# A DLRM tower on one core: fourteen of a pass's 62 quads computed with batch rows on partitions and summed by ScalarE

## The chip, the cores and the metric

The kernel runs on one core of a Trainium2 chip. Its time is that of the device, in microseconds: the median of three runs, 435.21 us (435.0 to 435.69). The engines are TensorE (PE; PEld is its weight load), VectorE (DVE), ScalarE (ACT), GpSimd (POOL) and SyncE (SP). All data is fp32.

## The reference

1024 examples, 32 fields, one embedding of 64 numbers per field, looked up by id. For each of the 496 pairs of fields a 64x64 matrix of its own gives one number per example, `pij`. They pass through a linear layer of 256, and then two layers with relu and one output:

```python
e = jnp.stack([tbl_f[ids[:, f]] for f in range(32)], axis=1)   # 1024 x 32 x 64
p, q = e[:, rows, :], e[:, cols, :]                            # 496 pairs
pij = jnp.einsum('bpe,dpe,bpd->bp', p, kernel, q)
h = jnp.concatenate([pij @ W.T + b, dense_ctx], axis=1)        # 256 + 16
h = jnp.maximum(h @ W_top1 + b_top1, 0.0)
h = jnp.maximum(h @ W_top2 + b_top2, 0.0)
y = h @ W_top3
```

(The first line is shortened; the reference writes out 32 tables.)

## The kernel before, in words

**Passes and blocks.** The batch is cut into five passes of 128, 256, 256, 256 and 128 rows (`PASS_ROWS`). A block is a pair of fields, 128 numbers; a pass has 16. GpSimd gathers each field of each tile of 128 rows by an indirect DMA (L382), 256 in all, into one of `GSLOTS` buffers `gathered`, and waits before it reuses one until the block in it has been transposed. Blocks must be in `xt` with the numbers on partitions and the examples on the free axis. In the first two passes TensorE transposes them into `tp` (L401) and ScalarE stores them (L570, `xt<-tp`); these "events" stand at places that a planner picks (`event_places`). In the later passes VectorE transposes squares of 32x32 (`turn`, L553), SyncE writes the squares to DRAM in four DMAs (`move_out`, L335) and reads them back in the order that is wanted (`move_in`, L344). The planner puts a turn before a product at least six steps ahead of its need.

**Steps.** A step holds four pairs: its centre field of block n is multiplied with the two fields of block m (`kres` holds the matrices), for both halves h of the 128 partitions. Two steps make a quad, a pass has 124 steps. A macro step (`MACROS`) is as many steps as fill 512 columns: four in a pass of 128 rows, two in one of 256; so there are 31 or 62 in a pass, 248 in all, numbered from 0. For each, TensorE makes products in one of three PSUM buffers `t_ps` (L430), VectorE multiplies them by the other factor into one of eight buffers `prod` (L535), and TensorE adds over the partitions with a 0/1 matrix `sel` of 32 columns (`sum_over_e`, L448): each matmul puts two rows of `pij` into the accumulator `acc`, and a quarter of `pij`, 16 quads, is complete in it before ScalarE stores it (`pij<-acc`). Sums go in groups of up to four macro steps, three steps behind. A few steps ("Y", "Z") need fields in other places; ScalarE copies them into `mixed` (`mix`, seven copies, four times a pass), six steps ahead of use where it can.

**Order.** Each engine has one queue in program order. SyncE's goes, for each block, `move_out(b)` and then `move_in(b - 1)`, with the dense inputs between passes. Behind the passes come the layers: `w_eff`, the product of W and W_top1 made at the start, is applied to `pij` (L475), ScalarE finishes (L627).

## Time and profile before

| | us |
|---|---|
| median of three runs | 435.21 |
| the profiled execution | 434.91 |
| its span | 433.1 |
| TensorE busy | 414.0 (96%) |
| VectorE busy | 304.9 (70%) |
| GpSimd busy | 243.0 (56%) |
| ScalarE busy | 82.7 (19%) |

Of the profiled execution 1.8 us lie outside the span. Passes begin near 21, 75, 168, 254 and 340 us, and the layers at 385. In the slices of the page a digit is the busy share in tenths; in the stage table the numbers in brackets are instructions that start there. A matmul of fp32 appears as two instructions in the trace. In a timeline the bracket says how long the engine had been idle and what ended that; a merged row "x7" covers seven instructions. "issue" is a wait for nothing that the profile shows.

### The profile page before, as it was taken

The numbers are of one execution on the slowest core, as the hardware profiler recorded it, in microseconds if no ns is written. First come the engines' busy times: TensorE is split into PE (matmuls) and PEld (weight loads), VectorE is DVE, ScalarE is ACT, GpSimd is POOL, SyncE is SP. The second block draws the span as 40 slices with busy tenths as digits, with TensorE's granted clock in tenths as the row PEclk, the third lists the DMA queues.
The fourth block names the chain that finished last, engine by engine and source line by source line (L and its number), as shares of the span: only waits on it lengthen the run. The fifth ranks groups of instructions, "written<-read, shape, count | busy, mean of one in ns | idle before, by whom it ended". The sixth has DMA issues, their size and how long they took to land.

```text
span 433.1 us, 11854 instructions
## 1 busy us (share of the span) xinstructions
PE 414.0 (96%) x5140; PEld 297.0 (69%) x5140; DVE 304.9 (70%) x319; ACT 82.7 (19%) x199; POOL 243.0 (56%) x260
## 2 busy tenths in 40 slices
PE   5579999989999999899999999999999999999997
PEld 3348999656777766677777667777776799965442
DVE  0127777777878898879889998889999888850000
ACT  1232305130030032112000603030005011201222
POOL 5777777777777777777777777777770000000000
PEclk9889999999999999999999999999999999999999
DMA  6897111111112333434334433344342100000000
GB/s 193 302 316 267 28 30 31 26 24 30 28 25 41 77 76 77 81 74 86 75 76 82 88 74 77 78 81 93 79 77 56 35 5 4 3 2 2 0 0 1
DMA packets 64246, 30.35 MB, mean 70 GB/s; under 512 B 50913, under 2 KB 57905, under 8 KB 64194
## 3 DMA queue, kind: packets, MB, share of 16 engines
q1 hardware_dynamic: 55458, 20.14, 18.4%
q0 software_dynamic: 8192, 8.40, 9.9%
q10 hardware_dynamic: 544, 1.05, 0.7%
q8 instruction: 40, 0.66, 0.6%
q14 instruction: 12, 0.10, 0.1%
HBM read 24.32 MB, written 5.25 MB: 68 GB/s over the span
## 4 chain that ended last, share of the span: by engine, by line
PE 90%; DMA 2%; POOL 2%; issue 2%; DVE 2%; ACT 1%; SPq 1%; ACTq 0%; DVEq 0%
PE t_ps L430 51%; PE acc L448 26%; PE t_ps L475 10%; POOL gathered L382 2%; PE tp L401 2%; DMA gathered<-tbl_dram,idx 1%; PE tp L406 1%; DVE prod L535 1%; SPq L335 1%; DMA idx<-ids_dram 1%; ACT xt L570 1%; DMA xt<-squares_dram 1%; PE t_ps L504 0%; DVE b_fold L544 0%; ACT w_eff L570 0%
## 5 line engine op out<-in xcount | busy, mean ns | idle before, releaser
L535 DVE TENSOR_TENSOR prod<-t_ps,xt 128x1024 f32<-128x1024 f32 (+1 forms) x248 | 272.1, 1144 | 73.9 <-PE t_ps L430 69.5
L382 POOL DMA_INDIRECT gathered<-tbl_dram,idx x256 | 242.8, 948 | 81.0 <-issue 76.5
L430 PE MATMUL t_ps<-xt,kres 64*128 64x256 f32 (+1 forms) x2480 | 237.3, 342 | 6.1 <-ACT xt L570 3.8
L430 PEld LDWEIGHTS t_ps<-xt,kres 64*128 64x128 f32 x2480 | 197.7, 188 | 45.4 <-issue 23.8
L448 PE MATMUL acc<-prod,sel 128*32 128x256 f32 (+1 forms) x2480 | 120.7, 339 | 0.0
L448 PEld LDWEIGHTS acc<-prod,sel 128*32 128x32 f32 x2480 | 69.6, 110 | 42.0 <-issue 8.7
L570 ACT ACTIVATE mixed<-xt 64x256 f32<-64x256 f32 (+2 forms) x140 | 55.4, 395 | 33.0 <-DMA xt<-squares_dram 26.0
L570 ACT ACTIVATE pij<-acc 128x256 f32<-128x256 f32 (+1 forms) x20 | 6.8, 341 | 200.9 <-PE acc L448 200.9
L475 PE MATMUL t_ps<-pij,w_eff 128*128 128x512 f32 x64 | 28.0, 595 | 0.0
L535 DVE TENSOR_TENSOR prod<-t_ps,mixed 128x1024 f32<-128x1024 f32 (+1 forms) x20 | 20.1, 1003 | 7.5 <-PE t_ps L430 4.0
L475 PEld LDWEIGHTS t_ps<-pij,w_eff 128*128 128x128 f32 x64 | 12.0, 190 | 14.7 <-issue 14.5
L570 ACT ACTIVATE xt<-tp 128x128 f32<-128x128 f32 (+2 forms) x20 | 8.5, 426 | 56.2 <-PE tp L401 56.2
L553 DVE STREAM_TRANSPOSE turned<-gathered 128x256 f32<-128x256 f32 (+1 forms) x48 | 18.6, 387 | 0.0
L401 PE MATMUL tp<-ident,gathered 128*128 128x128 f32 x48 | 9.7, 298 | 4.6 <-ACT w_eff L570 2.8
L475 PE MATMUL t_ps<-kres,w_sb 128*128 128x512 f32 x32 | 13.9, 592 | 0.0
L401 PEld LDWEIGHTS tp<-ident,gathered 128*128 128x128 f32 x48 | 5.3, 141 | 12.4 <-ACT w_eff L570 6.7
L475 PEld LDWEIGHTS t_ps<-kres,w_sb 128*128 128x128 f32 x32 | 6.1, 190 | 7.7 <-issue 7.7
L627 ACT ACTIVATE kres<-t_ps,b_eff 128x512 f32<-128x512 f32 x8 | 5.5, 687 | 28.5 <-PE t_ps L475 28.5
L406 PE MATMUL tp<-pij 128*128 128x512 f32 x16 | 10.1, 764 | 0.4 <-ACT xt L570 0.4
L393 PE MATMUL acc<-ident 128*128 128x128 f32 x12 | 2.9, 434 | 5.1 <-DMA ident<-ident_dram 5.1
L406 PEld LDWEIGHTS tp<-pij 128*128 128x128 f32 x16 | 3.6, 250 | 3.6 <-issue 3.0
L393 PEld LDWEIGHTS acc<-ident 128*128 128x128 f32 x12 | 2.6, 329 | 5.1 <-DMA ident<-ident_dram 5.1
(13 smaller groups left out, 12.7 us busy)
## 6 DMA issues: line engine op xcount, KB each, us to landing
kres<-kres_dram SPq DMA_DIRECT2D x9, 768.0 KB, 6.2
gathered<-tbl_dram,idx POOLq DMA_INDIRECT x256
squares_dram<-turned SPq DMA_DIRECT2D x128, 32.0 KB
xt<-squares_dram SPq DMA_DIRECT2D x32, 128.0 KB
squares_dram<-turned SPq DMA_DIRECT2D x64, 16.0 KB
xt<-squares_dram SPq DMA_DIRECT2D x16, 64.0 KB
pij<-w_pair_dram ACTq DMA_DIRECT2D x1, 512.0 KB, 4.1
pij<-w_dram ACTq DMA_DIRECT2D x1, 512.0 KB, 5.2
```

Of the source, the lines that this page charges most:

```text
L335: sp.dma_start(squares[b % YSLOTS, :, :, 0:k, q, :].rearrange("k r t c -> r t k c"), turned[32 * q:32 * q + 32, b % YSLOTS, 0:k, :].rearra ...
L382: pool.indirect_dma_start(out=gathered[b % GSLOTS][:, t, DIM * half:DIM * (half + 1)], out_offset=None, in_=tables[f], in_offset=bass.Indi ...
L393: pe.matmul(acc[:, 0:P], ident[:], ident[:], start=True, stop=True)
L401: mm = pe.transpose(tp[:, at:at + P], gathered[b % GSLOTS][:, t, :], ident[:])
L406: mm = pe.matmul(tp[:], wp_sb[:, c, P * what:P * (what + 1)], w1_sb[:, c, :], start=(c == 0), stop=(c == 1))
L430: mm = pe.matmul(t_ps[:, i % TBUFS, h, s * rows:(s + 1) * rows], kres[64 * h:64 * h + 64, (first + s) * P:(first + s + 1) * P], xt[64 * h: ...
L448: mm = pe.matmul(acc[32 * col:32 * col + 32, 0:rows], sel[:, 30 - 2 * c:62 - 2 * c], prod[:, i % PRODS, h, s * rows:(s + 1) * rows], start ...
L475: mm = pe.matmul(banks[n % len(banks)], w, x, start=(k == 0), stop=(k == len(terms) - 1))
L535: last = nc.vector.tensor_tensor(to[:, :, s:s + at, :], t[:, :, s:s + at, :], factors(i, s, at), ALU.mult)
L553: nc.vector.transpose(turned[:, b % YSLOTS, 0:k, :].rearrange("p t n -> p (t n)"), gathered[b % GSLOTS][:, 0:k, :].rearrange("p t n -> p ( ...
L570: return nc.scalar.activation(dst, src, ACT.Copy)
L627: nc.scalar.activation(dst, banks[n % len(banks)], ACT.Relu, bias=bias).then_inc(act_done, 1)
```

## The change

Of the 62 quads of a pass, fourteen, namely all steps with n of at least 2 and m of 0 or 1 (the first four fields), become kind "B". For them TensorE takes a tile of 128 examples of `xt` as the stationary side and 256 columns of `kres` as the moving one, so that the product has examples on partitions. VectorE multiplies it by the block as gathered (`xb`, which now keeps blocks 0 and 1 of two passes) into one of two buffers `bprod`. ScalarE adds up each run of 64 columns by an activation with `accum_out`, 16 per macro step and at most four behind each macro step of its program (`B_RATE`), into a column of `b_sums`. At the end of a pass four matmuls a tile turn `b_sums` into `acc`, with the identity between zeros (`wide`) as moving side. "B" macro steps are seven bunches of four steps, put between the others at `B_PLACES`; their rows form most of the last quarter of `pij`. `gathered` has seven buffers instead of eight, mixing is placed four steps ahead instead of six, and in passes of 256 rows `move_in(b)` stands right behind `move_out(b)`.

```diff
...
+B_FIRST = 2
+B_PLACES = (0, 3, 6, 9, 12, 16, 20)
+B_FIELDS = 4
 def steps_of_a_pass():
-    steps = []
+    steps, b_steps = [], []
     def extra(kind, w):
         a = 8 * w
...
     for n in range(1, BLOCKS):
         for m in range(n - n % 2):
-            steps.append(("R", m, n, (2 * n, (2 * m, 2 * m + 1)), (2 * n + 1, (2 * m, 2 * m + 1))))
+            other = n >= B_FIRST and 2 * m < B_FIELDS
+            (b_steps if other else steps).append(
+                ("B" if other else "R", m, n, (2 * n, (2 * m, 2 * m + 1)), (2 * n + 1, (2 * m, 2 * m + 1))))
         if n % 8 == 7:
             steps += [extra("X", n // 4 - 1), extra("X", n // 4)]
         if n % 4 == 0:
             steps += [extra("Y", n // 4 - 1), extra("Z", n // 4 - 1)]
-    return steps + [extra("Y", 3), extra("Z", 3)]
-STEPS = steps_of_a_pass()
+    steps += [extra("Y", 3), extra("Z", 3)]
+    assert len(b_steps) == 4 * len(B_PLACES)
+    out, quads = [], []
+    for u in range(len(steps) // 4 + 1):
+        for b, place in enumerate(B_PLACES):
+            if place == u:
+                out += b_steps[4 * b:4 * b + 4]
+                quads += [len(steps) // 2 + 2 * b, len(steps) // 2 + 2 * b + 1]
+        out += steps[4 * u:4 * u + 4]
+        quads += [2 * u, 2 * u + 1][:len(steps[4 * u:4 * u + 4]) // 2]
+    return out, quads
+STEPS, QUADS = steps_of_a_pass()
 NSTEPS = len(STEPS)
-assert NSTEPS == FIELDS * (FIELDS - 1) // 8
+assert NSTEPS == FIELDS * (FIELDS - 1) // 8 and sorted(QUADS) == list(range(NSTEPS // 2))
 MACROS = [(p, s, HALF // PASS_ROWS[p]) for p in range(NPASS) for s in range(0, NSTEPS, HALF // PASS_ROWS[p])]
...
+def is_b(i):
+    return STEPS[MACROS[i][1]][0] == "B"
+B_MACROS = [i for i in range(NM) if is_b(i)]
+B_NUMBER = {i: b for b, i in enumerate(B_MACROS)}
+SUM_MACROS = [i for i in range(NM) if not is_b(i)]
+SUM_NUMBER = {i: n for n, i in enumerate(SUM_MACROS)}
+BPRODS = 2
 def quarter_of(i):
     p, s, _ = MACROS[i]
-    return p, s // Q_STEPS
+    return p, QUADS[s // 2] // Q_QUADS
...
     out = []
-    for _, members in itertools.groupby(range(NM), quarter_of):
+    for key, members in itertools.groupby(SUM_MACROS, quarter_of):
         members = list(members)
         n = -(-len(members) // GROUP)
         cuts = [len(members) * k // n for k in range(n + 1)]
-        out += [members[a:b] for a, b in zip(cuts, cuts[1:])]
+        out += [(key, members[a:b]) for a, b in zip(cuts, cuts[1:])]
+        if key[1] == QUARTERS - 2 and quarter_of(SUM_MACROS[-1])[1] == key[1]:
+            out.append(((key[0], QUARTERS - 1), []))
...
+SUMS_AT = [members[-1] + LAG if members else last_macro(p) + LAG + 1 for (p, _), members in zip(GROUP_QUARTERS, GROUPS)]
+SUMS_BEHIND = {at: g for g, at in enumerate(SUMS_AT) if at < NM}
...
 NB = NPASS * BLOCKS
-GSLOTS = 8
+GSLOTS = 7
+B_BLOCKS = B_FIELDS // 2
+def slot_of(b):
+    p, n = b // BLOCKS, b % BLOCKS
+    if n < B_BLOCKS:
+        return GSLOTS + B_BLOCKS * (p % 2) + n
+    return (p * (BLOCKS - B_BLOCKS) + n - B_BLOCKS) % GSLOTS
+SLOT = [slot_of(b) for b in range(NB)]
...
         MIX_USES.append((p, w, uses[0], uses[-1]))
 MIX_AT = {}
 for n, (p, w, first, _) in enumerate(MIX_USES):
-    at = max(first - (6 if p else 1), PLACE[p * BLOCKS + 4 * w + 3], MIX_USES[n - 2][3] + 1 if n > 1 else 0)
+    at = max(first - (4 if p else 1), PLACE[p * BLOCKS + 4 * w + 3], MIX_USES[n - 2][3] + 1 if n > 1 else 0)
     assert at <= first
     MIX_AT.setdefault(at, []).append(n)
+B_RATE = 4
+B_PARTS_AT, parts = {}, []
+for i in range(NM):
+    B_PARTS_AT[i], parts = parts[:B_RATE], parts[B_RATE:]
+    parts += [(i, part) for part in range(16 if is_b(i) else 0)]
+assert not parts
...
         kres = sb("kres", [P, NSTEPS * P])
         prod = sb("prod", [P, PRODS, 2, 512])
         gathered = [sb(f"gathered{i}", [P, 2, P]) for i in range(GSLOTS)]
+        xb = sb("xb", [P, 2, 2, B_BLOCKS, P])
+        bprod = sb("bprod", [P, BPRODS, 2, 512])
+        b_sums = sb("b_sums", [P, 2, 2, P])
         turned = sb("turned", [P, YSLOTS, 2, P])
         mixed = sb("mixed", [P, 2, 2, 2, max(PASS_ROWS)])
         pij = sb("pij", [P, QUARTERS, BATCH])
...
                     sp.dma_start(free_rows(pij, g)[:, rows],
                                  dense_t[FREE_ROWS * g:FREE_ROWS * (g + 1), rows]).then_inc(dense_in[p], 16)
             for b in range(TURNED, NB):
                 move_out(b)
-                if b > TURNED:
-                    move_in(b - 1)
-                if (b - 1) % BLOCKS == BLOCKS - 1:
-                    load_dense((b - 1) // BLOCKS - 1)
+                behind = int(tiles_in(b) == 1)
+                if b - behind >= TURNED and tiles_in(b - behind) == tiles_in(b):
+                    move_in(b - behind)
+                if b % BLOCKS == 0 and b // BLOCKS >= 2:
+                    load_dense(b // BLOCKS - 2)
             move_in(NB - 1)
             for p in range(NPASS - 2, NPASS):
                 load_dense(p)
...
-                if GSLOTS <= b < GSLOTS + TURNED:
-                    pool.wait_ge(tp_filled, EVENT_OF[b - GSLOTS] + 1)
-                elif b >= GSLOTS + TURNED:
-                    pool.wait_ge(turned_ready, TURN_OF[b - GSLOTS] + 1)
+                a = BEFORE_IN_SLOT[b]
+                if a is not None:
+                    if a < TURNED:
+                        pool.wait_ge(tp_filled, EVENT_OF[a] + 1)
+                    else:
+                        pool.wait_ge(turned_ready, TURN_OF[a] + 1)
+                    if n < B_BLOCKS:
+                        last = max(i for i in B_MACROS if MACROS[i][0] == a // BLOCKS)
+                        pool.wait_ge(prod_ready, last + 1)
...
                         pe.wait_ge(tp_stored, EVENT_OF[b] + 1)
                 if i >= TBUFS:
                     pe.wait_ge(prod_ready, i - TBUFS + 1)
-                for s in range(k):
+                for j in range(2 if is_b(i) else 0):
+                    s, at = (first, P * j) if k == 2 else (first + 2 * j, 0)
+                    for h in range(2):
+                        mm = pe.matmul(t_ps[:, i % TBUFS, h, 256 * j:256 * (j + 1)],
+                                       xt[64 * h:64 * h + 64, STEPS[s][2], XT_AT[p] + at:XT_AT[p] + at + P],
+                                       kres[64 * h:64 * h + 64, s * P:(s + 2) * P], start=True, stop=True)
+                for s in range(0 if is_b(i) else k):
                     for h in range(2):
                         centre = STEPS[first + s][3 + h][0]
                         mm = pe.matmul(t_ps[:, i % TBUFS, h, s * rows:(s + 1) * rows],
...
-                if g and quarter_of(GROUPS[g - 1][0]) != (p, q):
+                if g and GROUP_QUARTERS[g - 1] != (p, q):
                     pe.wait_ge(pij_ready, p * QUARTERS + q)
-                pe.wait_ge(prod_ready, GROUPS[g][-1] + 1)
+                if GROUPS[g]:
+                    pe.wait_ge(prod_ready, GROUPS[g][-1] + 1)
                 for i in GROUPS[g]:
                     _, first, k = MACROS[i]
                     for s in range(k):
-                        c = (first + s) // 2 % 16
+                        c = QUADS[(first + s) // 2] % Q_QUADS
                         for h in range(2):
                             col = 2 * ((first + s) % 2) + h
                             mm = pe.matmul(acc[32 * col:32 * col + 32, 0:rows], sel[:, 30 - 2 * c:62 - 2 * c],
-                                           prod[:, i % PRODS, h, s * rows:(s + 1) * rows],
-                                           start=(c == 0), stop=(c == 15 or first + s >= NSTEPS - 2))
+                                           prod[:, SUM_NUMBER[i] % PRODS, h, s * rows:(s + 1) * rows],
+                                           start=(c == 0), stop=(c == Q_QUADS - 1))
+                if g in QUARTER_END and q == QUARTERS - 1:
+                    pe.wait_ge(b_summed, b_macros_until(p))
+                    tiles = rows // P
+                    for t in range(tiles):
+                        for col in range(4):
+                            mm = pe.matmul(acc[32 * col:32 * col + 32, 0:rows], b_sums[:, p % 2, t, 32 * col:32 * col + 32],
+                                           wide[:, P * (1 - t):P * (1 - t) + rows],
+                                           start=(t == 0 and not GROUPS[g]), stop=(t == tiles - 1))
...
-                _, first, k = MACROS[i]
+                p, first, k = MACROS[i]
+                if is_b(i):
+                    if i == min(b for b in B_MACROS if MACROS[b][0] == p):
+                        for b in range(p * BLOCKS, p * BLOCKS + B_BLOCKS):
+                            dve.wait_ge(block_in[SLOT[b]], landed(b))
+                    dve.wait_ge(t_ready, i + 1)
+                    n = B_NUMBER[i]
+                    if n >= BPRODS:
+                        dve.wait_ge(b_summed, n - BPRODS + 1)
+                    to, t = (x.rearrange("p h (j c) -> p (h j) c", j=k // 2)
+                             for x in (bprod[:, n % BPRODS, :, :], t_ps[:, i % TBUFS, :, :]))
+                    nc.vector.tensor_tensor(to, t, factors(i, 0, k), ALU.mult).then_inc(prod_ready, 1)
+                    return
...
-                if i >= PRODS:
-                    dve.wait_ge(summed, GROUP_OF[i - PRODS] + 1)
+                n = SUM_NUMBER[i]
+                if n >= PRODS:
+                    dve.wait_ge(summed, GROUP_OF[SUM_MACROS[n - PRODS]] + 1)
...
+                if b % BLOCKS < B_BLOCKS:
+                    for t in range(k):
+                        last = nc.vector.transpose(turned[:, b % YSLOTS, t, :], block_tile(b)[:, t, :])
+                else:
+                    last = nc.vector.transpose(turned[:, b % YSLOTS, 0:k, :].rearrange("p t n -> p (t n)"),
+                                               block_tile(b)[:, 0:k, :].rearrange("p t n -> p (t n)"))
+                last.then_inc(turned_ready, 1)
+            for x in (wide[:, 0:P], wide[:, 2 * P:], b_sums[:]):
+                nc.vector.memset(x, 0.0).then_inc(b_sums_clear, 1)
...
+            def sum_b(i, part):
+                p, first, k = MACROS[i]
+                n = B_NUMBER[i]
+                h, j, m, half = part // 8, part // 4 % 2, part // 2 % 2, part % 2
+                s, t = (first + m, j) if k == 2 else (first + 2 * j + m, 0)
+                row = pij_row(s, h, half) % P
+                if n == 0 and part == 0:
+                    act.wait_ge(b_sums_clear, 3)
+                if part == 0:
+                    act.wait_ge(prod_ready, i + 1)
+                x = bprod[:, n % BPRODS, h, 256 * j + 128 * m + 64 * half:256 * j + 128 * m + 64 * half + 64]
+                last = nc.scalar.activation(x, x, ACT.Copy, accum_out=b_sums[:, p % 2, t, row:row + 1])
+                if part == 15:
+                    last.then_inc(b_summed, 1)
...
+                    sum_b(b, part)
             count = [0]
...
```

ScalarE in the third pass, before: copies to `mixed` and a store of `pij`.

```order
L570 ACTIVATE pij<-acc 128x256 [waits summed]
L570 ACTIVATE mixed<-xt 64x256 [waits moved2,moved1,moved3,moved0,prod_ready]
L570 ACTIVATE mixed<-xt 64x256 x3
L570 ACTIVATE mixed<-xt 64x512
L570 ACTIVATE mixed<-xt 64x256 x2
L570 ACTIVATE pij<-acc 128x256 [waits summed]
L570 ACTIVATE mixed<-xt 64x256 [waits moved2,moved1,moved3,moved0,prod_ready]
```

The same place in the changed program:

```order
L748 ACTIVATE bprod,b_sums<-bprod 128x64 x11
L697 ACTIVATE pij<-acc 128x256 [waits summed]
L748 ACTIVATE bprod,b_sums<-bprod 128x64 x4
L748 ACTIVATE bprod,b_sums<-bprod 128x64 [waits prod_ready]
L748 ACTIVATE bprod,b_sums<-bprod 128x64 x15
L748 ACTIVATE bprod,b_sums<-bprod 128x64 [waits prod_ready]
L748 ACTIVATE bprod,b_sums<-bprod 128x64 x15
L748 ACTIVATE bprod,b_sums<-bprod 128x64 [waits prod_ready]
L748 ACTIVATE bprod,b_sums<-bprod 128x64 x3
L697 ACTIVATE mixed<-xt 64x256 [waits moved2,moved1,moved3,moved0,prod_ready]
L697 ACTIVATE mixed<-xt 64x256 x3
```

Between the same two kinds of rows now stand the sums, sixteen to a wait for a product.

TensorE in the second pass, before: a group of sums (`acc<-prod,sel`, sixteen or twelve matmuls) behind each four or three products of four matmuls.

```order
L448 MATMUL acc<-prod,sel 32x256 [waits prod_ready]
L448 MATMUL acc<-prod,sel 32x256 x15
L430 MATMUL t_ps<-xt,kres 128x256 [waits prod_ready]
L430 MATMUL t_ps<-xt,kres 128x256 x3
L430 MATMUL t_ps<-xt,kres 128x256 [waits prod_ready]
L430 MATMUL t_ps<-xt,kres 128x256 x3
L430 MATMUL t_ps<-xt,kres 128x256 [waits prod_ready,tp_stored]
L430 MATMUL t_ps<-xt,kres 128x256 x3
L448 MATMUL acc<-prod,sel 32x256 [waits prod_ready,pij_ready]
L448 MATMUL acc<-prod,sel 32x256 x11
```

In the changed program, two products of the new kind (`t_ps<-kres,xt`) between two others, and the next group of sums:

```order
L524 MATMUL t_ps<-xt,kres 128x256 [waits prod_ready]
L524 MATMUL t_ps<-xt,kres 128x256 x3
L518 MATMUL t_ps<-kres,xt 128x256 [waits prod_ready]
L518 MATMUL t_ps<-kres,xt 128x256 x3
L518 MATMUL t_ps<-kres,xt 128x256 [waits prod_ready,tp_stored]
L518 MATMUL t_ps<-kres,xt 128x256 x3
L524 MATMUL t_ps<-xt,kres 128x256 [waits prod_ready]
L524 MATMUL t_ps<-xt,kres 128x256 x3
L543 MATMUL acc<-prod,sel 32x256 [waits prod_ready]
L543 MATMUL acc<-prod,sel 32x256 x15
```

A group is now behind four or six products, of which two are of the new kind every eight or ten steps. Near the start of the next pass stand the new rows, eight matmuls:

```order
L524 MATMUL t_ps<-xt,kres 128x256 [waits prod_ready]
L524 MATMUL t_ps<-xt,kres 128x256 x3
L551 MATMUL acc<-wide,b_sums 32x256 [waits b_summed,pij_ready]
L551 MATMUL acc<-wide,b_sums 32x256 x7
```

They wait for ScalarE's last sums of the pass, and the products of the next pass are queued behind them.

SyncE in the third pass, before: the way in of a block behind the way out of the next, whose slot has the next number.

```order
L344 DMA xt<-squares_dram 128x256 [waits out_moved2]
L335 DMA squares_dram<-turned 64x4x32 [waits moved0,turned_ready]
L335 DMA squares_dram<-turned 64x4x32 x3
L344 DMA xt<-squares_dram 128x256 [waits out_moved3]
L335 DMA squares_dram<-turned 64x4x32 [waits moved1,turned_ready]
L335 DMA squares_dram<-turned 64x4x32 x3
L344 DMA xt<-squares_dram 128x256 [waits out_moved0]
```

In the changed program:

```order
L424 DMA xt<-squares_dram 128x256 [waits out_moved3]
L415 DMA squares_dram<-turned 64x4x32 [waits moved0,turned_ready]
L415 DMA squares_dram<-turned 64x4x32 x3
L424 DMA xt<-squares_dram 128x256 [waits out_moved0]
L415 DMA squares_dram<-turned 64x4x32 [waits moved1,turned_ready]
L415 DMA squares_dram<-turned 64x4x32 x3
L424 DMA xt<-squares_dram 128x256 [waits out_moved1]
```

Each way in now waits for the slot that the four rows ahead of it have filled.

## Rows read from the trace of the kernel before

**Rows 1.** The page, busy times and 40 slices.
```profile
PE 414.0 (96%) x5140; PEld 297.0 (69%) x5140; DVE 304.9 (70%) x319; ACT 82.7 (19%) x199; POOL 243.0 (56%) x260
...
PE   5579999989999999899999999999999999999997
...
PEclk9889999999999999999999999999999999999999
```
**Rows 2.** Busy time of each engine by stage, core 0.
```profile
core 0: us, PE busy (x) PEld busy (x) DVE busy (x) ACT busy (x) POOL busy (x), PEclk, DMA share, GB/s
...
168.00:254.00 86.00, 84.74 (x986) 60.01 (x982) 76.48 (x78) 13.88 (x32) 64.98 (x70) 1.00 0.40 78
254.00:340.00 86.00, 86.00 (x1002) 61.13 (x994) 78.20 (x88) 13.04 (x32) 53.15 (x57) 1.00 0.38 77
21.00:385.00 364.00, 357.04 (x4932) 270.44 (x4933) 302.28 (x315) 69.33 (x177) 229.48 (x243) 0.99 0.31 69
```
**Rows 3.** Waits of the whole span.
```profile
DVE prod L535 <- PE t_ps L430: 73.5, 60, 19.3
...
ACT mixed L570 <- DMA xt<-squares_dram: 26.0, 5, 9.2
...
PE t_ps L430 <- ACT xt L570: 3.8, 7, 0.7
```
**Rows 4.** Timeline of TensorE in pass 1: start, length, instruction, count.
```profile
99.67 1.93 PE L448 MATMUL acc<-prod,sel 128*32 128x256 f32 x32
101.53 3.72 PE L430 MATMUL t_ps<-xt,kres 64*128 64x256 f32 x32
105.19 1.93 PE L448 MATMUL acc<-prod,sel 128*32 128x256 f32 x32
```
**Rows 5.** The chain that ended last, pass 4: start, length.
```profile
355.02 1.89 PE acc L448 x64
356.90 3.77 PE t_ps L430 x64
```
**Rows 6.** Groups of ScalarE by shape.
```profile
L570 ACT ACTIVATE mixed<-xt 64x256 f32<-64x256 f32 x80 | 33.1, 414 | 32.4 <-DMA xt<-squares_dram 26.0 <-DVE prod L535 5.4
L570 ACT ACTIVATE mixed<-xt 64x128 f32<-64x128 f32 x48 | 14.7, 306 | 0.5
```
**Rows 7.** Timelines of ScalarE at 153 us, whole and in pieces.
```profile
153.10 0.38 ACT L570 ACTIVATE pij<-acc 128x256 f32<-128x256 f32 x1 [21.69 <-PE acc L448]
153.38 3.18 ACT L570 ACTIVATE mixed<-xt 64x256 f32<-64x256 f32 x7
...
153.38 0.40 ACT L570 ACTIVATE mixed<-xt 64x256 f32<-64x256 f32 x1
...
153.79 0.84 ACT L570 ACTIVATE mixed<-xt 64x256 f32<-64x256 f32 x2
```
**Rows 8.** Groups of VectorE by shape, and three products at 256 us.
```profile
L553 DVE STREAM_TRANSPOSE turned<-gathered 128x256 f32<-128x256 f32 x32 | 13.8, 433 | 0.0
...
L553 DVE STREAM_TRANSPOSE turned<-gathered 128x128 f32<-128x128 f32 x16 | 4.7, 296 | 0.0
...
256.56 3.48 DVE L535 TENSOR_TENSOR prod<-t_ps,xt 128x1024 f32<-128x1024 f32 x3
```
**Rows 9.** Timelines: two gathers, then the way of one block to TensorE.
```profile
162.21 0.95 POOL L382 DMA_INDIRECT gathered<-tbl_dram,idx  x1 [0.31 <-issue]
163.46 0.94 POOL L382 DMA_INDIRECT gathered<-tbl_dram,idx  x1 [0.30 <-issue]
...
171.57 0.43 DVE L553 STREAM_TRANSPOSE turned<-gathered 128x256 f32<-128x256 f32 x1
172.03 2.53 SPq L335 DMA_DIRECT2D squares_dram<-turned  x4
...
179.85 0.59 SPq L344 DMA_DIRECT2D xt<-squares_dram  x1
...
182.10 1.14 PE L430 MATMUL t_ps<-xt,kres 64*128 64x256 f32 x8 [1.26 <-DMA xt<-squares_dram]
```
**Rows 10.** Timeline of TensorE: the transposes of blocks (1,6) and (1,7).
```profile
86.41 0.66 PE L401 MATMUL tp<-ident,gathered 128*128 128x128 f32 x4
```

## What the change does to the time, forecast from these rows

> **What bounds the kernel now.** I read the 40 slices first, then a table of the span by stage, then the waits, then the timeline at three places. From the fourth slice to the end TensorE is busy in at least nine tenths of nearly every slice, at a granted clock of nine tenths or more, 1.00 by stage [rows 1, 2]. By stage it is busy 84.74 of 86 us in the third pass and 86.00 of 86 in the fourth [rows 2]. Those two stages also show who comes next: VectorE 76.5 and 78.2 us, ScalarE 13.9 and 13.0. TensorE's longest kind of wait behind the start is 3.8 us in all, for stored blocks, while VectorE waited 73.5 us for TensorE [rows 3]. So within the passes the sum of TensorE's instructions is the time, and whatever leaves that queue leaves the span, until something else is late. GpSimd is such a something: its gathers stand 0.30 us apart at "issue", and nothing else in between: 1.25 us from one start to the next (162.21 to 163.46), 256 times [rows 9].
>
> A macro step is 512 columns for both halves. In a pass of 256 rows four products and one group of sums repeat every 105.19 - 99.67 = 5.52 us: the sums take 101.53 - 99.67 = 1.86, the products 3.66 [rows 4]. In a pass of 128 rows a group of sums of four is 1.88 (356.90 - 355.02) and four products are 3.77 [rows 5].
>
> **TensorE.** Of the 62 macro steps of a 256-row pass 14 lose their sums: 14 x 1.86/4 = 6.5 us less. Eight matmuls of 256 columns (the turned sums) come back; a group of 16 such takes 1.86, so +0.93. Net -5.6, three passes: -16.7. In a 128-row pass 7 of 31: 7 x 1.88/4 = 3.3 less, four matmuls of 128 columns more, 1.88 x 4/32 = 0.24: -3.05, two passes: -6.1. TensorE's sum is 22.8 us shorter. The products of the other kind have the same number of matmuls of 64 rows and 256 columns, only with the roles of xt and kres changed; I take 0.915 a macro step as in [rows 4], and in 128-row passes 4 of 256 columns stand for 8 of 128 (0.943 to 0.915, 14 times, -0.4). If exchanging roles cost anything it would be a load of weights of the same 64x128 shape; bounds 0 and a tenth of 56 x 0.915 = 5 us. A pass would then be 85.6 - 5.6 = 80 us, if TensorE alone counted.
>
> **VectorE.** It does one product per macro step as before, three in 3.48 us, 1.16 each [rows 8]. It was busy 78.2 us in a stage of 86 and now has 80 for it: still below, but at 98%, so small shifts no longer disappear. I allow 0.5 us a pass. The two turned blocks of a pass that are now done in two pieces add 2 x (2 x 0.296 - 0.433) = 0.3 us [rows 8]. Three memsets at the start lie in front of the first product, where VectorE is idle.
>
> **ScalarE, the disputed price.** 56 macro steps x 16 = 896 new activations of 128x64, each with a sum of its row as second output. The trace has no such form. From below: 64x128 takes 0.306 and 64x256 0.414 [rows 6], so 0.84 ns a column and 0.25 us for 64 columns; and a full-height pij copy of 0.38 us lets the next one start 0.28 after it (153.10 to 153.38), while the mixing copies, which go from one half of the partitions to the other, start 0.41 apart (153.38 to 153.79), their whole length [rows 7]. Full-height sums could therefore stand 0.25 - 0.10 = 0.15 us apart if reading the row sum is free. From above: if the row sum costs an instruction of its own, as long as the fixed part of these rows (0.306 - 128 x 0.00084 = 0.20), and nothing overlaps, 0.25 + 0.20 = 0.45. Its other work between 21 and 385 us is 69.3 us [rows 2] of 364, so ScalarE becomes the bound where 896c + 69.3 reaches the 347 us that I forecast for this stretch, c = 0.31, and the change turns into a loss at c = 0.33. I take c = 0.25: an overlap of 0.10 and a readout that costs about as much. A 256-row pass then holds 224 x 0.25 + 14 = 70 us of 80, and it is hidden; bprod has two buffers and a macro step's 16 parts are spread over four steps, so a delay of four steps (5 us) is absorbed. Each mix, 3.18 us in one piece [rows 7], fits into that.
>
> The Trainium skill, "ScalarE: Activation LUTs", section "What ACT_TABLE_LOAD costs", gives an ACTIVATE with immediate operands 186 ns + 0.833 ns a column and lets neighbours overlap by about 93 ns. Its length for 256 columns, 0.40 us, agrees with the first mixing copy; its overlap is seen behind pij and not between the mixing copies. By it c is 0.15 plus the readout and ScalarE has 50 us to spare.
>
> **The gathers and the way of turned blocks.** This takes back part of the gain. The gathers keep their pace, 64 x 1.25 = 80 us per 256-row pass, just what TensorE now needs. And the plain steps now run ahead in n: block (2,7), the 40th, is first needed at macro step 100 instead of 103, block (1,6) with its pair at step 36 instead of 38. That pair was transposed at 86.41 [rows 10]. Counted back from 163.46, the 128th gather, its last one, the 64th, started 80 us earlier, at 83.5, and has landed at 85.7. By step 36 the changed kernel would be there 2 to 3 us earlier than 86.4 and stands until then. So pass 2 starts at 163.5 instead of 168. The 40th block's last gather starts at 163.46 [rows 9]; with 0.94 and an assumed 1.3 for the transfer it has landed at 165.7, while its turn stands in VectorE's queue before the product of step 94, at 164. Then 0.4 for the turn, 4.1 for the way out (2.53 for four issues, and the last needs its landing), 2.25 for the way in (179.85 to 182.10 [rows 9]): 172.5, where step 100 would by itself have come at about the same time, 163.5 + 7 x 1.29. Before, the turn was at 171.57, the issue of the way in only behind the next block's four, at 179.85, and TensorE stood 1.26 us for it at 182.10 [rows 9]. By moving in at once this gap of 8.3 us shrinks to some 4.5; without that part of the change the step could not run before 176. The price is that SyncE now stands still until the way out has landed: about 4.7 us a block against 5.0 between blocks (4 gathers), so it keeps up on average, but blocks (3,5) to (3,7) are turned three and two steps apart (3.9, 2.6 us) and the last is some 2 us late. Seven general buffers instead of eight give 7 x 5.0 = 35 us from a gather to the reuse of its slot, against a turn that comes 6 us after landing: 0.
>
> **Start.** The third product needs block 6 instead of 5, the fourth block 7 instead of 6, a gather pair of 2.5 us each, and both remaining weight folds stand in front of the third. ScalarE's stores of transposed blocks, for which TensorE waits at once, come behind up to four parts (1 us) of sums; nine or so such places in passes 0 and 1. I charge 3 us, which eats the 3.1 us that pass 0 saves; bounds 0 and 8 (the 1.0 us at each).
>
> **The sum.** Lead over the old kernel: 0 at the end of pass 0; 4.5 at the start of pass 2 (5.6 less the wait for blocks); 11 at the start of pass 3 (5.6 + 1.3 for the stall that goes, - 0.5); 14.5 at the start of pass 4 (5.6 - 2 for the block that is late); 17.5 at its end; less 2 for VectorE's 98%. The layers behind, 385 to 433, stay: the last sum still stands behind the second product of the first layer. 434.9 - 15.5 = 419.4 for a profiled execution of 434.91 whose median of three is 435.21: 420. Its own range is 413 to 426: 412.4 is TensorE's whole 22.8, 426 has the start at 8 and a late block in each pass.
>
> **Rivals.** (a) *The blocks bind more than I think.* Turn, SyncE and landing form one chain at nearly the gathers' pace, and mixing on ScalarE waits for blocks (26.0 us before, at no cost [rows 3]); sums that queue behind such a wait now hold back bprod. If each 256-row pass loses 3 us more: 428. For: 9.2 us is the longest such wait, more than the 5 us absorbed. Against: mixing is placed two steps later and blocks arrive earlier.
> (b) *The row sums bind.* If the readout is an instruction of its own that does not overlap, c = 0.15 + 0.20 = 0.35: 896 x 0.35 + 69.3 = 383 us where 364 were, +19: 454. VectorE waits for b_summed, t_ps stays full, TensorE stands. It decides from c = 0.33 on; at 0.45 it would be 543. For: no row excludes it, and the mixing copies show no overlap. The Trainium skill, "VectorE: DVE Perf Modes", section "Two Vector instructions with no wait between them", says that on VectorE an operation with an accumulator output is two instructions; it says so of VectorE only, no row here shows one on either engine, and if it held for ScalarE this is the rival it would feed.
> (c) *It is not a gain at all but even*, c between 0.32 and 0.335: within 0.2% of 435.
>
> **Chances.** The forecast 0.50, (a) 0.15, (b) 0.31, (c) 0.04. Faster by over 0.2% (what a measurement of this kernel can tell from no change, its three runs lie within 0.69 us): 0.50 + 0.15 = 0.65, same 0.04, slower 0.31. For 8 times in 10 the range must reach into (b) up to c = 0.35: 411 to 455.
>
> **What would show it.** In the changed profile: the stage table with TensorE over nine tenths busy and ScalarE at 60 to 70 us in a 256-row pass; one row for the sums at about 0.25 us and its pitch; the sum row of TensorE down from 2480 to 1920 instructions. If (b) holds, ScalarE is busy throughout, VectorE's waits name the sums and TensorE's slices fall to eight. If (a) holds, waits for xt<-squares appear on TensorE near steps 100 and 162. I am wrong if ScalarE's pitch exceeds 0.31, or if products with kres as the moving side cost more than 0.915 a step.

## The result and the profile after

The changed kernel takes 442.26 us (median of four runs, 441.07 to 445.47), the kernel before 435.11 (434.97 to 435.69) beside it: 1.0173 times as long, 95% interval 1.0114 to 1.0233, so it is slower. I had forecast 420, faster. The time lies in the range I gave, 411 to 455, but the direction is wrong, and no rival gives it: (a) was 428, (b) 454. That it falls into the range is luck, since its slow side stood for row sums of 0.33 to 0.35 us each, and they take 0.24.

The page of the changed kernel: busy times, the slices of TensorE and of its clock, and the chain that ended last. Its profiled execution took 441.07 us.

```profile
PE 406.5 (93%) x4532; PEld 283.3 (64%) x4532; DVE 305.8 (70%) x326; ACT 299.2 (68%) x1991; POOL 241.9 (55%) x260
...
PE   4678998887999999699999995999999999999997
...
PEclk9778999898999999999999998999999999999999
...
PE 67%; DMA 9%; ACT 6%; SPq 6%; DVE 5%; issue 5%; POOL 1%; ACTq 0%; DVEq 0%
```

Beside [rows 1], TensorE is busy 7.5 us less, where my sum took 22.8 us of work from it, and idle 439.3 - 406.5 = 32.8 us instead of 19.1. The low digits show where: slices 1 to 4, 7 to 10 (66 to 110 us), 17 (176 to 187 us) and 25 (264 to 275 us); the clock's are low in slices 2 to 4, in 8, 10 and 25. These are the start and the places where passes 1, 2 and 3 begin.

The stages, columns as in [rows 2]; below the three long ones are 12 us of pass 0 (where the kernel before has a granted clock of 1.00), 4 us with a wait in pass 1, and the 4 us behind it:

```profile
168.00:254.00 86.00, 82.24 (x894) 56.96 (x894) 76.41 (x81) 67.33 (x480) 64.97 (x70) 1.00 0.38 77
254.00:340.00 86.00, 80.99 (x868) 55.38 (x866) 74.40 (x81) 64.38 (x463) 52.55 (x56) 0.98 0.35 69
21.00:385.00 364.00, 343.42 (x4203) 251.47 (x4203) 297.61 (x317) 276.93 (x1921) 228.56 (x243) 0.97 0.31 69
...
33.00:45.00 12.00, 10.73 (x160) 9.31 (x162) 8.00 (x11) 7.97 (x52) 9.14 (x10) 0.86 0.59 194
...
98.00:102.00 4.00, 0.50 (x4) 0.26 (x3) 3.32 (x3) 3.92 (x16) 3.09 (x4) 0.96 0.15 33
102.00:106.00 4.00, 3.92 (x22) 3.30 (x24) 1.64 (x2) 4.00 (x36) 3.08 (x4) 0.62 0.14 25
```

ScalarE is busy 67.3 us of 86, so it is not the bound; TensorE now has gaps in each of these stages. The waits name who makes them (columns as in [rows 3]):

```profile
ACT bprod L748 <- DVE bprod L641: 53.9, 21, 6.0
DVE prod L656 <- PE t_ps L524: 50.3, 44, 8.4
...
POOL gathered L469 <- DVE turned L678: 18.6, 7, 5.8
...
PE t_ps L524 <- ACT xt L697: 7.9, 7, 3.6
PE t_ps L524 <- DMA xt<-squares_dram: 7.9, 4, 2.8
...
PE t_ps L518 <- ACT xt L697: 2.8, 2, 2.3
...
DVE bprod L641 <- ACT bprod L748: 2.0, 2, 1.2
```

TensorE waits 10.7 us for ScalarE's stores (7.9 + 2.8; 3.8 before, [rows 3]) and 7.9 for ways in. VectorE waits only 2.0 us for the row sums themselves. And GpSimd, which waited 0.9 us for turned blocks before, stands 18.6 us for them, all of it behind 295 us: its last gather starts at 338.87 instead of 323.30.

To place the loss I read one event in each timeline, the start of the group of sums behind macro step i, and subtract (us; a positive lead is time won over the kernel before; e3, e4, e11 are below):

| lead at | forecast | changed | e3 | e4 | e11 |
|---|---|---|---|---|---|
| step 33 (pass 1 begins) | 0 | -4.4 | 0.5 | 1.8 | -0.7 |
| step 95 (pass 2) | 4.5 | -4.1 | 3.3 | 5.7 | -0.2 |
| step 157 (pass 3) | 11 | -3.5 | 1.2 | 9.3 | 1.5 |
| step 219 (pass 4) | 14.5 | -7.5 | -2.4 | 10.8 | 4.6 |
| end of the span | 15.5 | -6.2 | -1.1 | 14.2 | 5.3 |

Within pass 1, at step 49, the lead is -6.7. From step 95 to 107 the changed kernel takes 20.07 us where 18.09 were, from 157 to 169 22.47 where 16.56 were; on the other hand steps 107 to 157, amid passes, take 66.62 us where 69.17 were. Amid the passes the changed kernel gains, if less than forecast, and at their starts it loses.

**Pass 1: stores behind sums and a mix.** ScalarE, then TensorE, in the changed kernel, timeline columns as in [rows 4]:

```profile
97.29 3.17 ACT L697 ACTIVATE mixed<-xt 64x256 f32<-64x256 f32 x7
...
101.45 0.57 ACT L697 ACTIVATE xt<-tp 128x512 f32<-128x512 f32 x1
...
74.44 0.66 PE L488 MATMUL tp<-wide,gathered 128*128 128x128 f32 x4
77.41 3.47 PE L518 MATMUL t_ps<-kres,xt 64*128 64x256 f32 x16 [2.31 <-ACT xt L697]
...
102.08 4.32 PE L524 MATMUL t_ps<-xt,kres 64*128 64x256 f32 x24 [3.58 <-ACT xt L697]
```

TensorE stands 3.58 us until the store of 101.45 has ended; ahead of that store ScalarE had a mix of 3.17 us and sums on both sides of it. The products after the wait are slow as well: 24 records take 4.32 us here and 2.86 at 89.53, 16 take 3.47 against 1.89 at 109.16. The granted clock of 102 to 106 is 0.62, so it was at 1.2 GHz for most of the stretch, behind 3.58 us of idleness; from 106 to 110 it is 1.00 again, 2.4 GHz.

**Pass 3: ways in.** TensorE, SyncE's ways in, and VectorE's turns:

```profile
265.32 1.13 PE L524 MATMUL t_ps<-xt,kres 64*128 64x256 f32 x8
268.17 2.00 PE L524 MATMUL t_ps<-xt,kres 64*128 64x256 f32 x16 [1.71 <-DMA xt<-squares_dram]
272.92 2.08 PE L524 MATMUL t_ps<-xt,kres 64*128 64x256 f32 x8 [2.75 <-DMA xt<-squares_dram]
...
260.45 0.33 SPq L424 DMA_DIRECT2D xt<-squares_dram  x1
265.12 0.33 SPq L424 DMA_DIRECT2D xt<-squares_dram  x1
270.64 0.33 SPq L424 DMA_DIRECT2D xt<-squares_dram  x1
...
254.66 0.43 DVE L678 STREAM_TRANSPOSE turned<-gathered 128x256 f32<-128x256 f32 x1
258.39 0.42 DVE L678 STREAM_TRANSPOSE turned<-gathered 128x256 f32<-128x256 f32 x1
261.23 0.43 DVE L678 STREAM_TRANSPOSE turned<-gathered 128x256 f32<-128x256 f32 x1
```

Turns come 3.7 and 2.8 us apart, and SyncE, which now stands until each way out has landed, needs 4.7 and 5.5 us from one way in to the next. So a queue forms: the block turned at 261.23 goes in at 270.64, and TensorE waits for it until 272.92, 11.7 us after its turn. Pass 2 is alike, with waits of 0.71 and 2.72 us at 180.48 and 185.20.

### The profile page after: what moved, and what is told of

The parts are those of the page before. It is cut to its first block, busy times and chain, and to the rows that moved or that the text cites. A ratio compares the mean times of both kernels' runs of the same rounds, so it can differ in the third digit from the quotient of the medians.

```text
span 439.3 us, 12449 instructions
## 1 busy us (share of the span) xinstructions
PE 406.5 (93%) x4532; PEld 283.3 (64%) x4532; DVE 305.8 (70%) x326; ACT 299.2 (68%) x1991; POOL 241.9 (55%) x260
## 4 chain that ended last, share of the span: by engine, by line
PE 67%; DMA 9%; ACT 6%; SPq 6%; DVE 5%; issue 5%; POOL 1%; ACTq 0%; DVEq 0%
PE t_ps L524 30%; PE acc L543 16%; PE t_ps L578 10%; PE t_ps L518 8%; DMA squares_dram<-turned 6%; SPq L415 5%; DVE prod L656 3%; ACT bprod L748 3%; ACT mixed L697 2%; DVE bprod L641 1%; PE tp L493 1%; DMA gathered<-tbl_dram,idx 1%; PE tp L488 1%; DMA xt<-squares_dram 1%; ACT xt L697 1%
## 5 line engine op out<-in xcount | busy, mean ns | idle before, releaser
L469 POOL DMA_INDIRECT gathered<-tbl_dram,idx x224 | 211.4, 944 | 84.8 <-issue 64.6
L748 ACT ACTIVATE bprod<-bprod 128x64 f32<-128x64 f32 x896 | 214.7, 242 | 54.4 <-DVE bprod L641 53.9
L656 DVE TENSOR_TENSOR prod<-t_ps,xt 128x1024 f32<-128x1024 f32 (+1 forms) x192 | 207.9, 1123 | 49.0 <-PE t_ps L524 48.5
L524 PE MATMUL t_ps<-xt,kres 64*128 64x256 f32 (+1 forms) x1920 | 200.4, 350 | 17.0 <-ACT xt L697 7.9
L524 PEld LDWEIGHTS t_ps<-xt,kres 64*128 64x128 f32 x1920 | 154.8, 191 | 59.3 <-issue 16.4
L748 ACT ACTIVATION_READ_ACCUMULATOR bprod<-bprod 128x1 f32 x896 | 168.7, 188 | 0.0
L641 DVE TENSOR_TENSOR bprod<-t_ps,xb 128x1024 f32<-128x1024 f32 x56 | 66.9, 1211 | 28.1 <-PE t_ps L518 24.9
L518 PE MATMUL t_ps<-kres,xt 64*128 64x256 f32 x448 | 60.4, 402 | 2.8 <-ACT xt L697 2.8
L518 PEld LDWEIGHTS t_ps<-kres,xt 64*128 64x128 f32 x448 | 43.9, 198 | 12.1 <-ACT xt L697 2.5
L469 POOL DMA_INDIRECT xb<-tbl_dram,idx x32 | 30.3, 948 | 12.9 <-issue 9.1
L578 PEld LDWEIGHTS t_ps<-pij,w_eff 128*128 128x128 f32 x64 | 11.9, 190 | 14.4 <-issue 14.3
L578 PE MATMUL t_ps<-kres,w_sb 128*128 128x512 f32 x32 | 13.9, 593 | 0.0
```

What stands on the lines that cost most here:

```text
L469: pool.indirect_dma_start(out=block_tile(b)[:, t, DIM * half:DIM * (half + 1)], out_offset=None, in_=tables[f], in_offset=bass.IndirectOff ...
L518: mm = pe.matmul(t_ps[:, i % TBUFS, h, 256 * j:256 * (j + 1)], xt[64 * h:64 * h + 64, STEPS[s][2], XT_AT[p] + at:XT_AT[p] + at + P], kres[ ...
L524: mm = pe.matmul(t_ps[:, i % TBUFS, h, s * rows:(s + 1) * rows], kres[64 * h:64 * h + 64, (first + s) * P:(first + s + 1) * P], xt[64 * h: ...
L578: mm = pe.matmul(banks[n % len(banks)], w, x, start=(k == 0), stop=(k == len(terms) - 1))
L641: nc.vector.tensor_tensor(to, t, factors(i, 0, k), ALU.mult).then_inc(prod_ready, 1)
L656: last = nc.vector.tensor_tensor(to[:, :, s:s + at, :], t[:, :, s:s + at, :], factors(i, s, at), ALU.mult)
```

## The experiments

Edits are against the changed kernel unless they say otherwise. Ratios are to the kernel before, timed beside each, with 95% intervals. Planner code and indices are cut.

**e1: is moving in at once worth anything?**

```diff
-                behind = int(tiles_in(b) == 1)
-                if b - behind >= TURNED and tiles_in(b - behind) == tiles_in(b):
+                behind = 1
+                if b - behind >= TURNED:
```

> The changed kernel, with the way in of each block again behind the way out of the next (the order before the change). Theory A (what is lost in passes 2 and 3 is lost in SyncE's chain: turns two or three steps apart, 4.4 us a block on SyncE, TensorE standing 8 us for xt): this part of the change helped or did nothing by itself, and without it the blocks (2,6) to (2,8) come later still, since each waits for the next one's turn and four issues: +2 to +6 us against the changed kernel, about 446. Theory B (the loss is made in passes 0 and 1, by transposed blocks whose stores queue behind the sums on ScalarE): passes 0 and 1 are the same in both, so within 1 us of 442. If it is faster than 441, moving in at once was itself a loss.

467.04 us, 1.0708 [1.0651, 1.0765]. Far beyond what I had expected.

```profile
PE t_ps L524 <- DMA xt<-squares_dram: 30.0, 14, 6.5
...
POOL gathered L469 <- DVE turned L678: 48.2, 15, 9.1
```

Without that part the way of blocks costs TensorE 30.0 us instead of 7.9, and the whole change 32 us instead of 7. Moving in at once is worth 25 us here, and without it the change would be hopeless.

**e2: turns earlier.**

```diff
-        ahead = needs(min(i + 6, NM - 1))
+        ahead = needs(min(i + 9, NM - 1))
```

> The changed kernel with one number of the planner changed: a block is turned nine steps ahead of its need instead of six. Theory A: the waits for xt at the start of passes 2 and 3 (7.9 us in all, and the lowered clock of 0.94 behind them) go, and GpSimd no longer waits 18.6 us for turned blocks: 442.3 - 8 to - 10, about 433. Theory B: nothing before 168 us changes, the lead there stays -4 us, and the whole gains at most 2.

439.44, 1.0082 [1.005, 1.0115]: 2.8 us better than the changed kernel, far less than theory A's 8 to 10. Steps 157 to 169 take 16.6 us again (22.5 in the changed kernel), steps 95 to 107 still 21.7: there SyncE's blocks stand back to back, ways in at 165.62, 170.15, 175.36, 179.69, 184.00, 189.27, and no earlier turn helps.

**e3: without the load on ScalarE.** Only the last of a product's 16 row sums is made; the other 15 are left out, and with them their part of the result.

```diff
+                if part != 15:
+                    return
```

> The changed kernel with only the last of the 16 row sums of each macro step done by ScalarE, so fifteen sixteenths of the B part of pij are left out; everything else, waits and matmuls too, is the same. It takes 840 pairs of 0.24 us, 202 us, off ScalarE. Theory B: the stalls for stored blocks in passes 0 and 1 (about 10 us, with the lowered clock) go, the sum behind macro step 61 comes at about 118 instead of 128.7, and what is left of the loss is the waits for xt in passes 2 and 3: 442.3 - 10 to - 13, about 431. Theory A alone: 440 or more. If ScalarE were the only thing wrong: 418.

434.34, 0.9974 [0.9943, 1.0006]. 7.9 us of the 442.3 are owed to ScalarE's load. In the table 7.4 us of it are lost by step 95, in passes 0 and 1, where TensorE waits for ScalarE's stores; at the end the two profiled executions are only 5.1 us apart, since e3's is 1.6 us above its median and the changed kernel's 1.2 below. In passes 2 and 3 the waits for ways in remain (3.69 us at 179.23). Even with ScalarE all but free, the change wins nothing that these runs can tell from zero.

**e4: how much is to be had?** The kernel before, its order kept, without the sums of 14 quads a pass, so that these numbers of `pij` are missing.

```diff
+                        if c in (4, 8, 12) or (c == 6 and quad < 32):
+                            continue
```

> The kernel before, in its own order, with the sums of 14 of 62 quads of each pass left out on TensorE and nothing in their place (that part of pij is left out). TensorE's instructions get shorter by 3 x 6.5 + 2 x 3.3 = 26 us. If TensorE's sum is what bounds: 409. If VectorE's 1.13 to 1.16 us a product in longer runs of products, the gathers and the turned blocks take over, as my forecast had it in part: 413 to 420. This is the most that the change could have gained.

420.75, 0.9664 [0.9623, 0.9705]: 14.4 us, of the 3 x 6.5 + 2 x 3.3 = 26 us that TensorE has less to do. Its chain of waits says why, by engine and at its turning point:

```profile
POOL 51%; PE 29%; issue 17%; DMA 1%; DVE 0%; ACTq 0%; ACT 0%; DVEq 0%
...
286.66 0.94 POOL gathered L382
287.60 0.30 issue
287.90 3.15 DMA gathered<-tbl_dram,idx
291.06 0.02 issue
```

From the start to 287.9 us the chain is GpSimd's gathers, one every 1.25 us, and only behind them TensorE. In the kernel before that chain is 90% TensorE. So 11.6 of the 26 us were not to be had by shortening TensorE alone, and for the change itself, whose TensorE work is 22.8 us shorter, the same floor of about 420 should hold; no run shows it, and the nearest median is e11's 429. The forecast of 420 stands at this floor, so the floor is not what the forecast missed: the changed kernel is 21.5 us above it.

**e5: turns by the gathers' times.** The places of the turns come from a straight line through the landings:

```diff
+        at = max(at + 1, min(61 + int((6.9 + 1.2465 * (seen - 1) - 121) / 1.305) + 1, need - 5))
+        TURNS_BEFORE[at] = [b]
```

> The changed kernel with each turn placed by a straight line through the measured times (a block is turned about when its gathers have landed), so that the turns stand three to four steps apart everywhere and never two. Nine steps ahead (e2) took the waits for xt away in pass 4's approach and pass 3 but not in pass 2, where SyncE's way was already back to back, 4.7 us a block. Theory A (the bunching): the remaining waits at step 100 (3.2 us, and the slow clock behind) shrink too: 439.4 - 3 = 436. If it stays within 1 us of e2, the bunching was not what was left.

442.93, 1.0164 [1.0115, 1.0212]: no gain, where 436 was expected. The line supposes a program that is on time, and this one is 4 to 7 us behind the kernel before from pass 1 on; that this is the reason is only argued.

**e6: stores ahead of row sums.** No sums in a step that ends at a store, up to eight in others, a step later; a mix goes behind such a store.

```diff
+    if at + 1 in EVENTS_BEFORE and at + 1 < first:
+        at += 1
...
-    B_PARTS_AT[i], parts = parts[:B_RATE], parts[B_RATE:]
-    parts += [(i, part) for part in range(16 if is_b(i) else 0)]
+    rate = 0 if i + 1 in EVENTS_BEFORE else 8
+    B_PARTS_AT[i], parts = parts[:rate], parts[rate:]
+    parts += [(i - 1, part) for part in range(16 if i and is_b(i - 1) else 0)]
```

> The changed kernel with only ScalarE's order changed: no row sums in the step ahead of a store that TensorE waits for at once (up to eight in other steps), sums begin one step later, and the mixing copies that stood just ahead of such a store stand behind it. With the sums taken away (e3) the sum behind step 49 came 7.0 us earlier. Theory B: the order is what matters there, not ScalarE's total, so 3 to 6 of these 7 us come back: 438. If it is the total load, nothing comes back: 442.

437.87, 1.0063 [1.0044, 1.0082]: 4.4 us better, as expected. Step 49 comes 3.2 us earlier.

**e8: e5 and e6 together.**

> The edits of the last two but one together: turns by landing and stores first. If the two losses are separate, their gains add: 442.3 - 6 - 4 = 432, below the kernel before (435.2). If one feeds the other (an earlier pass 2 only meets blocks that have not come), the sum is less: 436.

434.59, 0.9993 [0.9972, 1.0015], 7.7 us better than the changed kernel and between the two theories; the places of e5, worth nothing alone, give 3.3 us here.

**e7 and e9: groups of three**, in the changed kernel and in the kernel before.

```diff
-GROUP = 4
+GROUP = 3
```

> The changed kernel with sums in groups of up to three macro steps instead of four, so fewer runs of six products between sums. Theory C (in runs of six TensorE goes at VectorE's pace, 5.79 us for six instead of 5.49, about 30 such runs, 7 to 9 us in all): -3 to -6 us, about 438, less what the additional group starts cost (0.3 us of weight load wait each, 15 more: +4). If the runs cost nothing: 445.

> The kernel before with groups of sums of up to three macro steps instead of four; nothing else differs. Theory A: the 8.8 us that groups of three gave to the changed kernel come from its runs of six products in a row, in which VectorE sets the pace and TensorE idles; the kernel before has no such run (at most four) and TensorE is busy there 96% already, so it moves by less than 2 us: 433 to 437. Theory B: groups of three are better in any kernel of this kind (sums come sooner, prod is freed sooner, the clock stays up): 428 or less.

e7: 433.45, 0.9966 [0.9942, 0.999], 8.8 us better than the changed kernel. e9: 441.9, 1.0155 [1.0123, 1.0186], outside both expectations. In e9 three macro steps take 119.23 - 115.01 = 4.22 us:

```profile
115.01 1.50 PE L448 MATMUL acc<-prod,sel 128*32 128x256 f32 x24
116.44 2.86 PE L430 MATMUL t_ps<-xt,kres 64*128 64x256 f32 x24
119.23 0.66 PE L401 MATMUL tp<-ident,gathered 128*128 128x128 f32 x4
```

Four take 5.52 [rows 4]; so a macro step is 1.30 and each group 0.3 us more, whatever its size. e9 has 29 groups more and is 7.2 us slower, 0.25 a group. e7 has 24 more, which should cost 6 us; so it removes some 15 us of something else.

Part of that are runs of six products. In the changed kernel such a run takes at least 5.79 us (136.71 to 142.50), where 1.5 times the 3.66 of four would be 5.49:

```profile
136.71 5.86 PE L524 MATMUL t_ps<-xt,kres 64*128 64x256 f32 x48
142.50 0.85 PE L543 MATMUL acc<-prod,sel 128*32 128x256 f32 x12
```

From step 107 to 157 it has five of them, 2.2 us over 5.49 in all (four take 5.79, one 6.51). e7 has none there and five groups more, and takes 66.91 us where the changed kernel takes 66.62: amid a pass the two effects cancel. The net gain is made elsewhere: 3.0 us of it by step 33, and in pass 3 the 22.5 us from step 157 to 169 become 18.0. TensorE there in e7:

```profile
262.24 2.86 PE L524 MATMUL t_ps<-xt,kres 64*128 64x256 f32 x24
265.03 1.07 PE L543 MATMUL acc<-prod,sel 128*32 128x256 f32 x16
267.87 1.14 PE L524 MATMUL t_ps<-xt,kres 64*128 64x256 f32 x8 [1.76 <-DMA xt<-squares_dram]
268.84 1.89 PE L518 MATMUL t_ps<-kres,xt 64*128 64x256 f32 x16
```

A group of sums, work that needs no new block, stands between the products that need one; there is one wait of 1.76 us instead of two of 1.71 and 2.75, and no slow products behind it. That the place of this group is the reason is read from these rows; no run moves it alone.

**e14: only e7's places of turns, groups of four.**

> The changed kernel with groups of four, but each turn of a block where the version with groups of three (e7) has it; nothing else differs. Theory A, e7's 8.8 us came from the groups themselves: 442 as the changed kernel, or 440. Theory B, they came from turns that stood less bunched: 434 to 436.

440.22, 1.0101 [1.0077, 1.0125]: 2.0 of the 8.8 us. Most of it came with the groups themselves.

**e10 to e12: e7 with e6's edits; then with e2's, or with e5's.**

> The changed kernel with groups of three and with ScalarE's stores of transposed blocks ahead of the row sums (the edits of e6 and e7 together). Alone they gave 4.4 and 8.8 us. Theory A, stores and runs of six are two separate losses, the first in passes 0 and 1, the second in all: they add up, 442.3 - 13.2 = 429. Theory B, both repair the same thing (TensorE standing still, and its clock falling after it, in pass 1): no better than the better one, 432 to 434.

> As e10, and blocks turned at least nine steps ahead of their need instead of six (the edit of e2, which alone gave 2.8 us and removed the stall at the start of pass 3). Theory A, three separate losses: 3 us below e10, 426. Theory B, with a shorter TensorE the gathers and SyncE's 4.4 to 4.7 us a block are what sets the pace, and earlier turns only make them bunch: equal to e10 within 1 us.

> As e10, and the turns placed by a straight line through the times at which the gathers land (the edit of e5, which with e6's gave 3.3 us more than e6 alone, and alone nothing). Theory A, it pays once the stores no longer stand in the way: 2 to 3 us below e10, 426. Theory B, e8's 3.3 us were the clock's or the mixing's and it gives nothing here: equal to e10 within 1 us.

e10: 431.32, 0.9925 [0.9896, 0.9954]. e11: 429.3, 0.9868 [0.9832, 0.9904]. e12: 432.24, 0.9948 [0.9923, 0.9973]. e10 lies between its two theories: the repairs overlap in part. Turns nine steps ahead give 2.0 us more in the medians (the intervals overlap), the line of e5 none. e11 is faster than the kernel before by 5.4 us, 1.3%, and than the changed kernel by 13.

**e13 and e15: the same with groups of four; and with groups of four cut where more than five products would stand between two.**

```diff
-        n = -(-len(members) // GROUP)
-        cuts = [len(members) * k // n for k in range(n + 1)]
-        out += [(key, members[a:b]) for a, b in zip(cuts, cuts[1:])]
+        parts = [[]]
+        for i in members:
+            behind = parts[-2][-1] if len(parts) > 1 else members[0] - 1
+            if len(parts[-1]) == GROUP or i - behind > 5:
+                parts.append([])
+            parts[-1].append(i)
+        out += [(key, part) for part in parts]
```

> The best version (e11: groups of up to three, stores ahead of row sums, turns nine steps ahead) with groups of four again. Groups of three alone cost the kernel before 7.2 us for 29 more groups, 0.25 us a group, and this one has 24 fewer groups than e11. Theory A, runs of six products between two groups of four (22 of them, VectorE is slower than TensorE there and each run ends in a wait) cost more than the fewer groups give: slower than e11's 429.3 by some 5 us, 432 to 436. Theory B, groups of three helped only because they put stores and turns elsewhere, and with stores and turns in order they are a loss: 24 x 0.25 = 6 us less, 423.

> As e13, with groups of up to four that are cut earlier where more than five products would stand between two groups: 57 groups, against 72 of e11 and 48 of e13, and 7 runs of six left against 22. Theory A of e13: all that groups of three give at 15 x 0.25 = 3.8 us less than they cost, 425 to 427. Theory B of e13: between e13 and e11 in proportion to the groups, some 2 us above e13.

e13: 433.02, 0.9958 [0.993, 0.9986] (ten runs, 429.6 to 435.4). e15: 431.47, 0.9935 [0.9914, 0.9956]. e13 is 3.7 us slower than e11, and their intervals do not touch: with 24 groups fewer it should be 6 us faster if groups of three gave nothing else, so theory A's size came true. Its reason only in part: e13 has the runs of six again, but from step 107 to 157 both take 66.5 us, and the traces part at the start of pass 2, where steps 95 to 107 take 21.7 us in e13 and 19.1 in e11. In e11, as in e7, a group of sums stands there in front of the product that waits, which waits 2.81 us (180.96); in e13 it waits 3.37 (180.50), and its 8 records take 1.60 us instead of 1.14. e15 meets neither of its theories (425 to 427, or 2 us above e13; it is 1.6 below). Its interval lies just above e11's and overlaps e13's, and its runs (428.1 to 433.0) overlap those of e11 (428.0 to 430.2), so how e15 ranks stays open.

## Why the prediction was wrong

In short: the work taken from TensorE and the price of a row sum were right. Three charges against the gain were too small, and two of them had the wrong mechanism or place: stores that TensorE waits for (3 us charged, some 10 measured), the way of turned blocks (2 us charged in one place, 8 more in two), and VectorE's pace in long runs of products (2 charged, 7 measured). The fall of the clock behind waits was in no term; its share is counted with the waits here.

**TensorE's work: right.** Products with exchanged roles cost the same. TensorE near step 95:

```profile
171.03 1.14 PE L524 MATMUL t_ps<-xt,kres 64*128 64x256 f32 x8
172.00 1.89 PE L518 MATMUL t_ps<-kres,xt 64*128 64x256 f32 x16
173.73 1.05 PE L524 MATMUL t_ps<-xt,kres 64*128 64x256 f32 x8
174.71 1.93 PE L543 MATMUL acc<-prod,sel 128*32 128x256 f32 x32
...
177.64 1.07 PE L551 MATMUL acc<-wide,b_sums 128*32 128x256 f32 x16
178.64 1.13 PE L524 MATMUL t_ps<-xt,kres 64*128 64x256 f32 x8
```

Four macro steps, two of them of the new kind, take 174.71 - 171.03 = 3.68 us against 3.66 [rows 4]. The turned sums take 1.00 us (177.64 to 178.64), forecast 0.93. But "whatever leaves that queue leaves the span, until something else is late" took all 22.8 us as gain, and I charged 7.3 us for what would be late, where 29.0 went; the paragraphs below say on what. The gathers, which I had at 80 us a pass, just what TensorE would need, and charged as two blocks that are late, are a floor at about 420 (e4: 26 us less work give 14). My own charges happened to lead to the same number, so this is not the step that failed.

**ScalarE's price: right.** I took 0.25 us a row sum with bounds 0.15 and 0.45. It is 0.24 from start to start:

```profile
200.53 0.24 ACT L748 ACTIVATE bprod<-bprod 128x64 f32<-128x64 f32 x1
200.68 0.19 ACT L748 ACTIVATION_READ_ACCUMULATOR bprod<-bprod 128x1 f32 x1
200.77 0.24 ACT L748 ACTIVATE bprod<-bprod 128x64 f32<-128x64 f32 x1
```

The readout is an instruction of its own, as rival (b) supposed, but it overlaps on both sides by 0.09 us. So ScalarE has 224 x 0.24 + 13.9 = 67.7 us in a 256-row pass, measured 67.3, forecast 70; rival (b), to which I gave 0.31, did not happen. The Trainium skill, "ScalarE: Activation LUTs", section "What ACT_TABLE_LOAD costs", gives 186 ns + 0.833 a column with overlaps of 93 ns; by it an activation of 64 columns is 0.239 us, and these rows, 0.24 long and overlapping their readouts by 0.09, agree. The Trainium skill, "VectorE: DVE Perf Modes", section "Two Vector instructions with no wait between them", splits an operation with an accumulator output in two on VectorE; these rows show the same split on ScalarE. What my argument lacked was not throughput but latency. (The 50 us to spare that I named beside c = 0.15 belong to c = 0.25; at 0.15 the same sum leaves 347 - 896 x 0.15 - 69.3 = 143.)

**Start and stores: the term that failed first.** I charged 3 us for stores of blocks behind up to four sums, with bounds 0 and 8, and had it pay for the start too. It was to leave a lead of 0 at step 33, and it was -4.4 there and -6.7 at step 49. Of the 4.4 us, 2.3 are the wait at 77.41 and 1.6 the slow products behind it, so up to there the charge about held. TensorE's waits for stores grew from 3.8 to 10.7 us. e3 without the load is 7.0 us earlier at step 49. I had priced "up to four parts (1 us)" a place and forgotten what stands beside them: where the sums of a step, the delayed rest of the last bunch and a mix of 2.3 or 3.2 us come together, the store is 2.3 to 3.6 us late (77.41, 102.08). e6 moved only this order and won 4.4.

**The way of turned blocks: right rows, wrong place.** I had SyncE at 4.7 us a block (measured 4.3 to 5.5) and saw three turns bunched for pass 3, costing 2 us. The planner bunches the turns of steps 90, 92 and 94 just as well, and I passed over those by placing them in a program that would be 4.5 us ahead. Cost in the timeline: 3.4 us of waits at the start of pass 2 (1.3 before) and 4.5 in pass 3, and some 1.4 us in slow products behind the latter (8 records in 2.08 us at 272.92 where 1.14 is usual, then 8 in 1.50 for 1.03). That is rival (a) in kind (0.15), though the part in which a mix holds back `bprod` did not show (2.0 us). And "seven general buffers: 0" failed: when turns came late GpSimd stood 18.6 us in pass 3, and its last gather is 15.6 us later. No run has eight buffers again, so how much of it is the missing buffer, and whether it cost any time, is not shown. e2 and e11 took the wait of pass 3 away, and in e11 the last gather starts at 322.61.

**The clock: not in the sum at all.** Mean granted clock was 0.992 before and is 0.973. With two levels, that is 2 x 0.027 x 439.3 = 24 us at 1.2 GHz, against 7 before; since TensorE was partly idle in them the loss is under half of those 17 us more, at most 8.5. Of the 17 us some 5 lie between 21 and 45 us, most of the rest behind three waits. Behind those of 2.31, 3.58 and 2.75 us (77.41, 102.08, 272.92) the products took 1.6, 1.5 and 1.4 us longer than usual. But a wait of about the same length at 185.20 was followed by full clock:

```profile
77.00:81.00 4.00, 3.59 (x17) 2.52 (x18) 1.30 (x2) 3.81 (x11) 3.08 (x4) 0.60 0.12 26
184.00:188.00 4.00, 2.80 (x32) 2.01 (x36) 1.96 (x3) 0.88 (x8) 3.08 (x4) 1.00 0.41 81
...
185.20 1.14 PE L524 MATMUL t_ps<-xt,kres 64*128 64x256 f32 x8 [2.72 <-DMA xt<-squares_dram]
```

In e6, on the other hand, a wait of 1.79 us was followed by 24 records in 4.55 us (89.00). So the length of a wait alone does not tell whether the clock falls. The kernels rank by mean clock nearly as by time: e1 0.955, changed 0.973, e7 0.984, e10 and e11 0.988, e4 0.992; e9 (0.988 at 442.6 us) does not fit, its loss being the groups. That the clock follows from waits, and is not a cause of its own, rests on these rows; no run varies the clock alone.

**VectorE's allowance: too small.** I allowed 0.5 us a pass and 2 in the sum. Steps 107 to 157 take 66.62 us where 50 x 80/62 = 64.5 were forecast, and steps 169 to 219 take 67.24. The 2.1 and 2.7 us are the runs of six products: five in each stretch, 2.2 and 2.8 us over 5.49 each, while runs of four with two products of the new kind still take 3.66. The 16 such runs without another wait in them cost 7.1 us in all. With a quarter of the sums gone, more products stand between two groups; TensorE makes one in 0.915 us [rows 4], VectorE multiplies one in 1.16 [rows 8], and `t_ps` has three buffers, so in a long run TensorE comes down to VectorE's pace. A share of 98% for the pass did not show this. That it is VectorE is argued from these times; no run changes VectorE's pace.

**The sum of it.** The changed kernel has 22.8 us less work on TensorE and is 6.2 us longer, so 29.0 us went elsewhere. An estimate from the rows: 6.9 us more of waits for stores and 3.0 in slow products behind them, 6.6 more for ways in and 1.4 behind them, 7.1 in runs of six, together 25.0. Against the forecast lead of 17.5 us before VectorE's 2, 23.7 us are missing: 4.4 by step 33, 4.2 in pass 1, 5.9 in pass 2, 7.5 in pass 3, 1.7 behind it.

## What to carry to other kernels

A load put on an idle engine must be judged by what it delays, not by its share: ScalarE had 20% to spare, and the first 7 us of loss came from a few short stores that TensorE waits for. VectorE is the second case: its work fit into the pass, but not into the longer runs of products. Before crediting work taken from the bound engine, leave that work out of the old kernel and look at its chain (e4): the next engine may be so near that a good part of the gain, here 11.6 of 26 us, does not exist. And where a serial chain paces the arrival of blocks, list every place where two are asked for in less than its period, not only the first found.

## What the hardware showed that I had not expected

An activation with `accum_out` is two instructions on ScalarE, 242 and 188 ns for 128x64, yet the pair repeats every 240 ns, since each overlaps the next by 90 ns; the mixing copies from one half of the partitions to the other overlap nothing [rows 7]. A group of sums on TensorE costs 0.25 to 0.3 us beyond its matmuls, which made groups of three 7.2 us dearer in the kernel before. And behind idle stretches of 2.31, 2.75 and 3.58 us TensorE's clock was at 1.2 GHz for most of the next 3 to 4 us (granted 0.60 from 77 to 81, 0.62 from 102 to 106), which added 40 to 70% to the price of these waits, while behind one of 2.72 us it was not.
